# Later start of x and the later loads, and another order of TensorE's work in layers 2 and 3

**Trace summary.** One profiled execution on the slowest core, in us unless ns is written; L12 is line 12 of the kernel. 1 busy time (PEld: TensorE's weight loads), 2 busy tenths in 40 slices (PEclk: granted clock), 3 DMA queues, 4 the chain that ended last, 5 costly groups with the idle time before them and its releaser, 6 DMA issues.

```text
span 166.7 us, 3130 instructions; the slowest of 8 cores (166.1 to 166.7 us)
## 1 busy us (share of the span) xinstructions
PE 161.8 (97%) x1297; PEld 139.1 (83%) x1297; DVE 74.2 (45%) x154; ACT 68.7 (41%) x132; POOL 59.2 (36%) x62
## 2 busy tenths in 40 slices
PE   7999999999999999999899999999999999999993
PEld 7857999897889998887798888888888888888882
DVE  0459896956797986693433211011110111031332
ACT  3270555735383733234297083352731633206000
POOL 5035009962164200507929156092380750000000
PEclk9999999999999999999999999999999999999999
DMA  5899995342000330000642330601500000000033
GB/s 123 226 308 319 325 330 179 140 155 102 0 4 0 98 157 0 6 0 4 232 169 106 94 157 0 252 0 53 203 0 0 0 0 0 4 0 0 0 126 126
DMA packets 4685, 16.66 MB, mean 100 GB/s; under 512 B 576, under 2 KB 1728, under 8 KB 3520
## 3 DMA queue, kind: packets, MB, share of 16 engines
q1 hardware_dynamic: 4320, 16.07, 28.4%
q10 hardware_dynamic: 352, 0.40, 0.7%
HBM read 15.42 MB, written 1.05 MB: 99 GB/s over the span
## 4 chain that ended last, share of the span: by engine, by line
PE 91%; DVE 3%; DMA 2%; ACT 2%; issue 1%; DVEq 0%
PE psum L492 87%; DMA first_pack<-in_first 2%; PE psum L639 1%; PE psum L600 1%; ACT turned_hi L956 1%; PE psum L647 1%; DVE residual L1162 1%; DVE conv_with_context L1182 1%; DVE merge_pack L1194 1%; ACT merge_pack L914 0%; ACT rows L948 0%; PE psum L685 0%; DVE rows L1364 0%; DVEq L1284 0%
## 5 line engine op out<-in xcount | busy, mean ns | idle before, releaser
L432 POOL TENSOR_TENSOR piece_lo<-piece_raw,piece_hi 128x512 fp32r<-128x512 f32 x36 | 45.9, 1305 | 51.8 <-ACT piece_hi L927 26.5
L1348 DVE TENSOR_TENSOR hidden_lo<-scratch,hidden_hi 128x512 fp32r<-128x512 f32 x16 | 12.3, 771 | 58.9 <-ACT hidden_hi L1039 58.9
L1034 ACT ACTIVATE scratch<-psum,later_pack 128x512 f32<-128x512 f32 x16 | 11.0, 690 | 41.0 <-PE psum L492 40.9
L492 PE MATMUL psum<-hidden_hi,piece_lo 128*128 128x512 f32 (+1 forms) x68 | 25.6, 377 | 0.0
L492 PE MATMUL psum<-hidden_hi,piece_hi 128*128 128x512 f32 (+1 forms) x68 | 25.6, 377 | 0.0
L492 PE MATMUL psum<-hidden_lo,piece_hi 128*128 128x512 f32 (+1 forms) x68 | 25.6, 376 | 0.0
L492 PE MATMUL psum<-turned_hi,piece_hi 128*128 128x256 f32 (+1 forms) x112 | 23.4, 331 | 0.6 <-ACT turned_hi L956 0.6
L492 PE MATMUL psum<-turned_lo,piece_hi 128*128 128x256 f32 (+1 forms) x112 | 23.3, 330 | 0.0
L492 PE MATMUL psum<-turned_hi,piece_lo 128*128 128x256 f32 (+1 forms) x112 | 23.2, 329 | 0.0
L927 ACT CAST piece_hi<-piece_raw 128x512 fp32r<-128x512 f32 x36 | 19.9, 620 | 2.3 <-DMA piece_raw<-in_pieces 2.3
L492 PEld LDWEIGHTS psum<-turned_hi,piece_hi 128*128 128x128 f32 x112 | 17.9, 189 | 3.4 <-issue 0.9
(11 more groups left out here) (163 smaller groups left out, 207.6 us busy)
## 6 DMA issues: line engine op xcount, KB each, us to landing
piece_raw<-in_pieces SPq DMA_DIRECT2D x9, 1024.0 KB, 5.9
rows<-in_xr SPq DMA_DIRECT2D x2, 512.0 KB, 9.8
piece_raw<-in_w SPq DMA_DIRECT2D x2, 512.0 KB, 10.8
residual<-in_x SPq DMA_DIRECT2D x2, 512.0 KB, 12.7
merge_pack<-in_merge SPq DMA_DIRECT2D x2, 384.0 KB, 5.9
lora_pack<-in_lora SPq DMA_DIRECT2D x1, 512.0 KB, 15.5
out<-rows SPq DMA_DIRECT2D x2, 256.0 KB, 2.8
later_pack<-in_later SPq DMA_DIRECT2D x1, 294.0 KB, 12.4
```

What stands on the lines that cost most here:

```text
L432: last = nc.gpsimd.tensor_tensor(part["lo"], raw[:, n % RAW_SLOTS, q], part["hi"].bitcast(F32), ALU.subtract)
L492: return nc.tensor.matmul(dst, lhsT, rhs, start=start, stop=stop)
L1034: nc.scalar.activation(hidden[:, f % 2], up_ps(f), ACT.Gelu_apprx_tanh, bias=later[:, LATER["interb"]][:, f:f + 1]).then_inc(gelu, 1)
L1348: nc.vector.tensor_tensor(hid["lo"][:, slot], hidden[:, f % 2], hid["hi"][:, slot].bitcast(F32), ALU.subtract).then_inc(hid_lo, 1)
```

**Old kernel.**

| what | before |
|---|---|
| median time | 169.09 us (168.95 to 169.22) |
| profiled execution, time | 168.71 us |
| its span, slowest core | 166.7 us |
| granted clock | 0.998 to 1.0 on all cores |
| TensorE busy | 161.8 us (97%) |
| VectorE, ScalarE, GpSimd busy | 74.2, 68.7, 59.2 us |
| DMA, GB/s, eight slices from the start | 123 226 308 319 325 330 179 140 |
| loads: first pack, merge packs, second, mix_a, turn pack | 284, 1024, 118.5, 140, 64.5 KB |
| loads: rows and W0, two each | 512 KB each |
| loads: x, two | 512 KB each |
| loads: later, mix_b, W2, adapters, band3 | 294, 136, 1024, 512, 192 KB |

**Reference program.**

```python
x = x + L0_ffn(L0_cond(x, cond))  # attention-weighted 32x32 channel mixing; x @ (W0 + low rank of 16 adapters) + bias
x = x + L1_ffn(L1_cond(x, cond))  # grouped 9-tap convolution + context; top-2 of 4 experts of rank 16
x = x + L2_ffn(L2_cond(x, cond))  # channel mixing again; x @ W2 + bias, and an adapter chosen by batch
x = x + L3_ffn(L3_cond(x, cond))  # grouped 9-tap convolution + context; 512 -> 2048, gelu, 2048 -> 512
```

**Modification.** SP waits for the first `mixed0` before it issues x, and issues x's second half behind W2 instead of in front of the later pack. On TensorE, the second part of the first tile of layer 2's product is spread over the places around the turns of layer 1's convolution; the second part of tile 1 is begun before the gates' turn; in layer 3 an adapter chunk goes behind the turn of block 1, and the last pass of one up product behind the second convolution.

```diff
             for n in range(2):
                 load(f"xr{n}", rows_all[:, 2 * n * ROWS:2 * (n + 1) * ROWS])
                 load_w0(n)
-            for h in range(HALVES):
-                load_x(h)
+
+            sp.wait_ge(mixed0, 1)
+            load_x(0)
             load("later", later[:])
             load("mix_b", mix_b[:])
             load_piece(W2)
+            load_x(1)
             load("lora", lora[:])
             load("band3", band3_pack[:])
...
             do_z(0, (0,), range(S))
+            do_z(0, (1,), range(2))
             pe.wait_ge(sums_kept, 2)
             do_back1(2)
             do_z(0, (0,), range(S, S + 2))
             do_back1(3)
+            do_z(0, (1,), range(2, S))
             do_z(0, (0,), range(S + 2, 2 * S))
-            do_z(0, (1,), range(2))
             do_feat(1)
-            do_z(0, (1,), range(2, 2 * S))
+            do_z(0, (1,), range(S, 2 * S))
             do_z(1, (0,))
+            do_z(1, (1,), range(2))
             do_gated_turn(1)
-            do_z(1, (1,))
+            do_z(1, (1,), range(2, 2 * S))
             do_delta(1)
...
             do_back3(0)
-            do_adapters(1, range(2))
+            do_adapters(1, range(1))
             do_back3(1)
-            do_adapters(1, range(2, S))
+            do_adapters(1, range(1, S))
...
-            for f in range(AHEAD - 1):
+            for f in range(AHEAD - 2):
                 do_up(f, 0)
+            do_up(AHEAD - 2, 0, TERMS[:2])
             do_conv3(1)
+            do_up(AHEAD - 2, 0, TERMS[2:])
             do_up(AHEAD - 1, 0, TERMS[:2])
             do_back3(2)
             do_back3(3)
```

**Effect.** Change in run time: +1.1%.

| | before | after |
|---|---|---|
| median time, same chip | 168.76 us (168.52 to 170.71) | 171.24 us (170.06 to 174.69) |
| ratio | 1 | 1.0112, 95% interval 1.0073 to 1.0151 |
| span of the cores in the profiled execution | 166.1 to 166.7 us | 167.3 to 168.2 us, core 4 172.8 us |
| their granted clock | 0.998 to 1.0 | 0.997 to 1.0, core 4 0.97 |

The change made the kernel about 1.1% slower, some 1.9 us. The profiled execution took 174.77 us, because core 4's clock fell for a while; the ratio leaves such executions out, so the waits are read from core 5, and core 4, whose clock fell only after 40 us, serves for what happened before that and for the clock itself.

A forecast was written before the change was run, and what follows sets the result against it. TensorE, busy 97% of the span, was taken as the bound. 169.1 us minus 0.5 (layer 2) minus 0.35 (layer 3) plus 0.05 (held loads) gave 168.3 us, 80% range 167.7 to 169.3.

The forecast's parts named there:

- the price of the hold: Early loads up to layer 1's features: holding them back wins nothing early and costs 0.05 us.
- 0.4 us to spare: Layer 1: ScalarE casts layer 3's first piece from 31.74, keeps the turned convolution at 35.09; features need it at 36.29.
- the 325 of the estimate: DMA queue after idling from about 16 to 20 us: 4.3 MB would move at some 325 GB/s.
- 33.5 was forecast for its landing: Loads: layer 3's first piece (up piece 0) would land near 33.5 us, against about 31 before.
- this way to the other side: Loads land another 2 us later, ScalarE's in-order work stalls TensorE ahead of the features by 1.6 us: 169.9 us; no separate chance.
- Early in the kernel nothing was won: Early kernel: holding loads wins nothing, since TensorE is dense and waits for no load after the first pack.
- 0.85: TensorE's new order: 0.5 us won in layer 2 and 0.35 us in layer 3.
- the 0.5 us expected in layer 2: Layer 2: four ready matmuls go before products that wait for VectorE's low parts, winning 0.5 us.
- the earlier turn: Layer 3: a block's turn comes 0.23 us sooner, pulling in ScalarE's cast and the waiting up projection.
- The second turn's wait: Layer 3: the second turn waited 0.40 us and gets another 0.48 us of products ahead of it.
- the convolution now waits 0.4 us for its edges: Layer 3: convolution asks for edges 0.48 us sooner; ScalarE finishes them at 75.94, so it will wait; size not given.
- about 0.1 us was counted: Layer 3: part of the 0.35 us counted there in all; the prediction gives this part no separate figure.

**Why the prediction was wrong.**

**Main cause.** The kernel became 1.1% slower because SP's wait for the first quarter of the mixing, ahead of x and the later loads, left the DMA queue almost empty from 16 to 19 us (0 to 26 GB/s on the eight cores, where it had moved 306 to 353). W2 then landed at 28.2 to 29.5 us instead of 25.2 to 26.2, and ScalarE, which casts W2 before it copies the windows of layer 1's convolution, held TensorE up by 0.5 to 1.5 us; up piece 0 did it a second time, by up to 1.1 us. With this hold alone the kernel took 1.014 times the time of before; with the hold released at 15 us, all else as changed, it took 0.9971 times. With the late hold kept, but ScalarE's copies put ahead of its casts, the kernel took 169.30 us: 1.4 of the 2.4 us came back, so ScalarE's order is the main path. Part of the rest goes through VectorE, which sums W2's columns for 3.9 us ahead of the convolution's context and held TensorE up by 0.4 to 0.6 us in two cores; the remainder is open.

**The step that failed** is the price of the hold. The prediction gave it 0.05 us; it cost about 2.4 us (1.0112 against 0.9971 with the release at 8 or 15 us). It saw the idle queue rightly, but followed only up piece 0 to its reader and compared that with 0.4 us to spare. Three terms were missing or too small:

- W2's own reader was not priced. Before, ScalarE had 0.8 to 2.2 us to spare between the end of W2's casts and the turned windows; the landing moved by 3.3 us in the mean. On core 5 the sum comes out: W2's cast came 3.5 us later, ScalarE had 1.2 us to spare and TensorE another 0.7 us before it needed the copy, which leaves 1.6 us, and TensorE waited 1.5. In the trace of before, the line with this pause stands three lines above that of up piece 0's cast.
- The queue did not come back at full rate. From 19 to 23 us it moved 174 GB/s on core 5 and 208 to 249 on the others, not the 325 of the estimate, so up piece 0 was cast at 35.0 to 36.5 us where 33.5 was forecast for its landing. Transfers behind W2 were not the main reason: keeping them back advanced W2's cast by about 0.5 us only. SP began to issue the first half of x at 18.0 to 18.5 us, and its first packet moved 0.9 to 1.1 us later (on core 5 at 19.34, after 18.40). The Trainium skill, page "DMA: Bandwidth & Descriptors", section "Specifications", gives about 0.6 us to the first byte on this path; counted from the end of the issue, which takes 0.33 us, the traces show 0.6 to 0.8 us. That explains the first microsecond only. Why the rate stayed low until 23 us is open: with the release at 15 us it was 237 to 285 GB/s in the same stretch, also below the 292 to 343 of before.
- The slowest of eight cores sets the time. The stretch in which the loads act, from the first product of layer 0 to the first feature product of layer 1, grew by 1.2 us in the best core and by 2.4 us in the worst. The waits also came with a lower clock in some executions (last section): in five of fourteen no core's clock dipped, and their median, 170.31 us, is about 1.5 us above before, instead of 1.9.

The prediction named this way to the other side (late loads, ScalarE in order, 169.9 us) and gave it too little weight: 0.4 us to spare was set against an estimate that was off by 2 us in the mean of the cores.

**What was right in kind.** Early in the kernel nothing was won. TensorE's new order won, but 0.4 to 0.5 us instead of 0.85: alone it took 168.28 us against 168.69. Of the 0.5 us expected in layer 2 about half stayed: from the first product of layer 2 to its last mixing, 20.33 us against 20.58; the rest was lost again behind the moved products, 0.1 us of it ahead of the adapters' product (0.63 us against 0.53 from the start of the last products to it). In layer 3 the earlier turn gave its 0.24 us. The second turn's wait went, but the convolution now waits 0.4 us for its edges in its place: from the first up product to the first down product it is 14.28 us against 14.26, nothing won where about 0.1 us was counted.

**What to carry to other kernels.**

Before you hold a load back, list every reader of every load behind it, and take each one's idle time just ahead of the read as the allowance; an engine that works in a fixed order passes the delay on to whatever stands behind the read, here copies that have nothing to do with W2. As long as the delay stays inside these allowances a hold costs nothing, as here with a release up to 15 us; beyond them, count the time in which the queue is empty, the lower rate behind it, and the worst core rather than the mean. When two ideas are changed together, time each alone: here the order won 0.4 us and the hold lost 2.4.

**What the runs showed of the hardware.**

TensorE's clock fell after short waits. On core 4 of the changed kernel TensorE had waited 1.00 us for the windows and 1.14 us for the turned convolution (38.67), and the granted clock was then:

```profile
36.00:40.00 4.00, 2.86 (x26) 2.65 (x25) 1.66 (x4) 2.63 (x5) 2.08 (x4) 1.00 0.69 231
40.00:42.00 2.00, 2.00 (x13) 2.00 (x13) 0.93 (x8) 0.22 (x1) 0.00 (x0) 0.58 0.09 33
42.00:50.00 8.00, 8.00 (x104) 5.45 (x118) 2.60 (x10) 2.77 (x8) 1.59 (x2) 0.50 0.00 1
50.00:52.00 2.00, 2.00 (x42) 1.35 (x11) 1.52 (x4) 0.91 (x5) 0.00 (x0) 0.86 0.00 0
```

0.50 is the lower level, 1.2 GHz; the engine was busy all through and got 2.4 GHz back after about ten microseconds. The core lost 4.1 us by it, twice what the waits themselves had cost: from layer 1's first feature product to layer 3's first down product it took 53.31 us, the other cores 49.2. Core 7 waited 1.4 and 0.6 us and kept its clock; what decides between the two is not shown. This was no single case: in 9 of 14 executions of the changed kernel one or two cores had a mean clock of 0.97 to 0.99, and in the 24 executions of the kernels without these waits (the new order alone, and the hold released at 8 or 15 us) no core fell below 0.997. The Trainium skill, page "TensorE: Matmul & The Clock Gate", section "What's actually happening", puts an idle array at 1.2 GHz; the trace agrees on the level, and shows besides that it can come after the waits, while the array is busy again.
